# Two-layer recurrent block: the next tile's mixes inside the recurrence, the gate directly behind the group norm, the scalings and pair sums later

## The diff under test

- The next tile's difference, token mix, hidden product and tanh, and the mixes W, K and V all move into the recurrence of tile n, behind masks 7, 11, 13 and 15. The hidden product of tile p and its mixes leave the feed-forward part. The decay's hidden product is written to PT in place of PM.
- K's projection is whole, behind `wkv_summed` and the first half of mixes R and G. The transposes of the group norm follow it, before the decay product and the first half of V.
- VectorE gates as soon as the weighted rows are there; the second halves of mixes R and G, all seven levels of decay products (`scale_weights`) and K's first scaling stand behind the gate. R's first scaling stands behind both token mixes of the feed-forward part.
- R is projected whole behind `turn_c`; G is projected in the pieces (0, 1), (2,), (3,) with pair sums 0, 1 and 2 between and behind them, and all later pair sums stand one or two places earlier in the feed-forward part.
- ScalarE takes K, the decay, V and R in that new order. GpSimd adds XA to all five mixes in one run.

```diff
         FIRST_TURN = [[u[0] for u in TURNS].index(i) for i in ORDER]
         AHEAD = 12
-        ADD_W_AT = 16
-        MIX_AFTER_MASK = {9: F_V}
+        MIX_AFTER_MASK = {11: F_W, 13: F_K, 15: F_V}
         MIX_DONE = {F_W: 2, F_K: 4, F_V: 6, F_R: 9, F_G: 10}
-        NKEY = 3
         PR += [flat(XM)[:, h * BANK:(h + 1) * BANK] for h in range(2)]
...
                 o = halves(OE[:, :], 1 << (PAIR_LEVELS - 1))[1]
                 nc.gpsimd.tensor_tensor(o, o, RD[:, :].rearrange("p (k t) -> p k t", t=1 << (PAIR_LEVELS - 1)), ALU.add).then_inc(s["pairs_joined"], 1)
                 if ln is not None:
-                    for f in (F_V, F_R, F_G):
+                    for f in range(NF):
                         add_mix(m, f)
                 if ln is not None:
                     first_products(m, True, 0, AHEAD, p + 1 if lp is not None else m + 1)
-                    last_products(m, p, lp)
+                    last_products(m)
                 pool.wait_ge(s["ffn_gated"], (n + 1) * B)
                 xn = X[:, bass.ds(tau * XT, XT)]
                 nc.gpsimd.tensor_tensor(xn, xn, FGATE, ALU.add).then_inc(s["tiles_done"], 1)
-                if lp is not None:
-                    add_mix(p, F_K)
             for f in range(NF):
                 add_mix(0, f)
             first_products(0, False, 0, AHEAD)
-            last_products(0, 1, 0)
-            add_mix(1, F_K)
+            last_products(0)
             tiles(pool, tile)
...
                 copy_halves(n, 5)
                 copy_halves(n, 6)
                 for j in range(1, len(ORDER)):
+                    if nxt and j == 3:
+                        hidden_tanh(m)
                     take_kt(n, j)
                 if nxt:
                     decay_hidden_tanh(m)
-                if nxt:
-                    take_k(m)
                 act.wait_ge(s["gcentred"], n + 1)
                 nc.scalar.activation(flat(SQ), flat(XM), ACT.Square).then_inc(s["gsquared"], 1)
                 act.wait_ge(s["gvar_ready"], n + 1)
                 nc.scalar.activation(GSTD[:, :], GSTD[:, :], ACT.Sqrt, bias=EPS, scale=1.0 / HS).then_inc(s["gstd"], 1)
                 if nxt:
-                    take_decay(m, ln)
+                    take_k(m)
                 act.wait_ge(s["gback"], n + 1)
                 for g in range(G):
                                                 scale=VEC[:, l, V_GNW, g:g + 1], bias=VEC[:, l, V_GNB, g:g + 1])
                 last.then_inc(s["gweighted"], 1)
                 if nxt:
+                    take_decay(m, ln)
+                deviations(n + 3, 0, 2 * B if lp is not None else B)
+                if nxt:
                     take_v(m)
-                deviations(n + 3, 0, 2 * B if lp is not None else B)
+                weight_c(n, l)
                 if nxt:
                     take_r(m)
                     copy_halves(m, 0)
-                weight_c(n, l)
                 if nxt:
                     copy_halves(m, 1)
                 if lp is not None:
...
             def decay_hidden(m):
                 pe.wait_ge(s["mixed"], m * NF + F_W + 1)
-                pe.wait_ge(s["mix_scaled"], m * 2 * NF + 2 * F_V + 1)
                 x = MX[MXBUF[F_W]]
                 for g in range(G):
                     for b in range(B):
-                        last = nc.tensor.matmul(PM[b * DD:(b + 1) * DD, 0:T], DEC1[:, g, :], x[:, g, b, :], start=(g == 0), stop=(g == G - 1))
+                        last = nc.tensor.matmul(PT[b * DD:(b + 1) * DD, 0:T], DEC1[:, g, :], x[:, g, b, :], start=(g == 0), stop=(g == G - 1))
                 last.then_inc(s["dhid_ready"], 1)
...
                     pe.wait_ge(s["kt_copied"], n * 2 * len(ORDER) + 2 * j)
                     transposes(KB[ORDER[j] % 3], h, s["kt_ready"])
-            def key_columns(m, l, groups):
-                pe.wait_ge(s["kt_copied"], m * 2 * len(ORDER))
-                project(m, l, F_K, "Wk", PT, "k_ready", groups)
+            def key(m, l):
+                pe.wait_ge(s["dhid_tanh"], m + 1)
+                project(m, l, F_K, "Wk", PT, "k_ready")
             def turn_first_k(m):
...
                 m, p = n + 1, n + 2
                 nxt = ln is not None
-                if nxt:
-                    pe.wait_ge(s["mix_scaled"], m * 2 * NF + MIX_DONE[F_K])
-                else:
-                    pe.wait_ge(s["ffn_gated"], n * B)
+                pe.wait_ge(s["fr_gate"], n)
                 pe.wait_ge(s["kt_copied"], n * 2 * len(ORDER) + 2)
                 state_products(n, (0, 1, 2, 3))
                 pe.wait_ge(s["ffn_gated"], n * B)
                 turn_k(n, 2)
                 if nxt:
                     pe.wait_ge(s["kv_masked"], n * NTURN + 8)
-                    mix(m, F_V)
+                    hidden(m, ln)
                 pe.wait_ge(s["kv_masked"], n * NTURN + 10)
                 pe.wait_ge(s["kt_copied"], n * 2 * len(ORDER) + 6)
                 state_products(n, (10, 11))
                 turn_k(n, 3)
                 if nxt:
-                    decay_hidden(m)
+                    mix(m, F_W)
                 apply(n, (10, 11))
                 pe.wait_ge(s["kv_masked"], n * NTURN + 12)
                 state_products(n, (12, 13))
                 if nxt:
...
-                    key_columns(m, ln, (0,))
+                    mix(m, F_K)
                 pe.wait_ge(s["kv_masked"], n * NTURN + 14)
                 pe.wait_ge(s["kt_copied"], (n + 1) * 2 * len(ORDER))
                 state_products(n, (14, 15))
                 apply(n, (12, 13))
                 if nxt:
-                    key_columns(m, ln, (1,))
+                    decay_hidden(m)
+                    mix(m, F_V)
                 apply(n, (14, 15))
-                if nxt:
-                    key_columns(m, ln, (2,))
                 pe.wait_ge(s["pairs_joined"], n + 1)
                 if nxt:
                     pe.wait_ge(s["kv_masked"], (n + 1) * NTURN)
                     mix_r_g(m, 0)
-                    project(m, ln, F_K, "Wk", PT, "k_ready", range(NKEY, G))
+                    key(m, ln)
+                pe.wait_ge(s["gnormed"], n + 1)
+                for c in range(C):
+                    last = nc.tensor.transpose(PO[:, c * T:(c + 1) * T], flat(XM)[:, c * P:(c + 1) * P], IDENT)
+                last.then_inc(s["gback"], 1)
+                if nxt:
                     decay(m)
                     pe.wait_ge(s["k_copied"], m + 1)
                     project(m, ln, F_V, "Wv", PT, "v_ready", HALVES[0])
                     mix_r_g(m, 1)
-                    project(m, ln, F_V, "Wv", PT, "v_ready", HALVES[1])
-                pe.wait_ge(s["gnormed"], n + 1)
-                for c in range(C):
-                    last = nc.tensor.transpose(PO[:, c * T:(c + 1) * T], flat(XM)[:, c * P:(c + 1) * P], IDENT)
-                last.then_inc(s["gback"], 1)
-                if nxt:
-                    pe.wait_ge(s["decay_done"], m + 1)
-                    project(m, ln, F_R, "Wr", PM, "r_ready", HALVES[0])
                 pe.wait_ge(s["gated"], n + 1)
                 pe.wait_ge(w_loaded["Wo"], (l + 1) * 16)
                 by_rows(PO, XM, W["Wo"], s["wo_ready"])
                 if nxt:
-                    project(m, ln, F_R, "Wr", PM, "r_ready", HALVES[1])
-                if nxt:
+                    project(m, ln, F_V, "Wv", PT, "v_ready", HALVES[1])
                     pe.wait_ge(s["mix_scaled"], (m + 1) * 2 * NF)
                 turn_c(n)
                 if nxt:
+                    pe.wait_ge(s["decay_done"], m + 1)
+                    project(m, ln, F_R, "Wr", PM, "r_ready")
                     pe.wait_ge(s["v_copied"], m + 1)
-                    project(m, ln, F_G, "Wg", PT, "g_ready", HALVES[0])
+                    project(m, ln, F_G, "Wg", PT, "g_ready", (0, 1))
                     pe.wait_ge(s["r_copied"], m + 1)
                 if lp is not None:
                     turn_a(p)
                 if nxt:
-                    project(m, ln, F_G, "Wg", PT, "g_ready", HALVES[1])
                     pe.wait_ge(s["state_done"], m + ln + 1)
                     pe.wait_ge(s["weighted_c"], (n + 1) * 2)
                     sum_pairs(m, 0, 1)
+                    project(m, ln, F_G, "Wg", PT, "g_ready", (2,))
+                    sum_pairs(m, 1, 2)
+                    project(m, ln, F_G, "Wg", PT, "g_ready", (3,))
+                    sum_pairs(m, 2, 3)
                 pe.wait_ge(s["fk_in"], n + 1)
                 pe.wait_ge(w_loaded["Wfk"], (l + 1) * 16)
                 square(PO, W["Wfk"], MX[0], s["fk_ready"], HALVES[0])
                 if nxt:
-                    sum_pairs(m, 1, 2)
+                    sum_pairs(m, 3, 4)
                 square(PO, W["Wfk"], MX[0], s["fk_ready"], HALVES[1])
                 if nxt:
-                    sum_pairs(m, 2, 3)
+                    sum_pairs(m, 4, 5)
                 if lp is not None:
                     pe.wait_ge(s["weighted_a"], p + 1)
                 pe.wait_ge(s["fr_in"], n + 1)
```

(130 more changed lines are left out.)

## What the kernel has to compute

```python
xa = ln(x); sx = shift(xa) - xa
t = tanh((xa + sx * maa_x) @ maa_w1).reshape(B, L, 5, 32)
mw, mk, mv, mr, mg = einsum('blfd,fdc->blfc', t, maa_w2)      # the five mixes
xw, xk, xv, xr, xg = (xa + sx * (maa_f + m_f) for f in w, k, v, r, g)
w = exp(-exp(time_decay + tanh(xw @ decay_w1) @ decay_w2))    # decay
r, k, v = xr @ Wr.T, xk @ Wk.T, xv @ Wv.T
g = silu(xg @ Wg.T)
for every step l:                                             # state s per head
    a = k_l[:, None] * v_l[None, :]
    out_l = r_l @ (u * a + s);  s = a + w_l[:, None] * s
y = group_norm(out) * gn_w + gn_b
x = x + (y * g) @ Wo.T
xc = ln(x); sxc = shift(xc) - xc
rr = sigmoid((xc + sxc * fmaa_r) @ fWr.T)
kk = square(relu((xc + sxc * fmaa_k) @ fWk.T))
x = x + rr * (kk @ fWv.T)
```

## The kernel as it stood

| | |
|---|---|
| median of 3 runs | 992.37 us |
| profiled execution: own time | 990.62 us |
| its span in the trace | 988.8 us |
| mean granted TensorE clock | 0.932 |
| TensorE matmuls busy | 888.9 us, 90% of the span |
| VectorE busy | 645.3 us, 65% |
| ScalarE busy | 310.2 us, 31% |
| GpSimd busy | 297.8 us, 30% |

### Profiler output for the unedited kernel

One profiled execution on the slowest core, in us unless ns is written; L12 is line 12 of the kernel. 1 busy time (PEld: TensorE's weight loads), 2 busy tenths in 40 slices (PEclk: granted clock), 3 DMA queues, 4 the chain that ended last, 5 costly groups with the idle time before them and its releaser, 6 DMA issues. The chain is left out here.

```text
span 988.8 us, 15141 instructions
## 1 busy us (share of the span) xinstructions
PE 888.9 (90%) x5888; PEld 611.0 (62%) x5888; DVE 645.3 (65%) x1151; ACT 310.2 (31%) x494; POOL 297.8 (30%) x196
## 2 busy tenths in 40 slices
PE   3985799999999999999999999999999999978567
PEld 2673487746876487746866477745866478635433
DVE  3337944888458854788478864788458874778330
ACT  2043214432244214332244214332144314332101
POOL 0425401542034321542035331452025431351000
PEclk9696699989999899989999899999999899989769
DMA  9300000000000003200012000000000000000000
GB/s 346 135 1 0 1 2 1 1 1 0 0 0 0 0 3 128 86 1 1 1 43 69 30 32 1 1 1 22 0 0 0 0 23 2 1 0 23 1 0 22
DMA packets 4932, 24.13 MB, mean 24 GB/s; under 512 B 592, under 2 KB 1232, under 8 KB 2704
## 3 DMA queue, kind: packets, MB, share of 16 engines
q1 hardware_dynamic: 4880, 23.41, 6.4%
HBM read 21.31 MB, written 2.10 MB: 24 GB/s over the span
## 5 line engine op out<-in xcount | busy, mean ns | idle before, releaser
L295 POOL TENSOR_TENSOR PR<-RB,KB 128x512 f32<-128x512 f32 x80 | 97.5, 1230 | 110.4 <-PE EX L643 62.3
L263 POOL TENSOR_TENSOR MX<-MX,XA 128x1024 f32<-128x1024 f32 x32 | 69.3, 2176 | 202.4 <-DVE MX L949 168.5
L289 POOL TENSOR_TENSOR PR<-RB,KB 128x512 f32<-128x512 f32 x16 | 37.7, 2379 | 125.0 <-DVE SQ L902 90.9
L643 PE MATMUL EX<-PR,CONST 64*64 64x512 f32 (+1 forms) x352 | 61.5, 624 | 15.0 <-issue 8.8
L1081 DVE TENSOR_TENSOR ST<-EX,CONST 128x512 f32<-128x512 f32 x64 | 41.9, 687 | 49.5 <-PE EX L655 49.2
L538 PE MATMUL PO<-Wfv,KT 128*128 128x512 f32 x128 | 72.4, 708 | 0.0
L578 PE MATMUL PM<-TH,MAA 32*128 32x256 f32 x192 | 60.6, 470 | 10.8 <-DVE MX L936 9.9
L997 DVE TENSOR_TENSOR QB<-EX,VB 128x512 f32<-128x512 f32 x56 | 38.6, 689 | 41.8 <-PE EX L643 41.7
L520 PE MATMUL PO<-MX,Wfk 128*128 128x256 f32 x256 | 62.0, 398 | 4.2 <-DVE MX L916 4.2
L520 PE MATMUL PT<-MX,Wk 128*128 128x256 f32 x256 | 64.6, 398 | 0.0
L529 PE MATMUL PO<-Wo,XM 128*128 128x512 f32 x128 | 59.4, 618 | 4.0 <-DVE XM L1125 4.0
(11 more groups left out here) (136 smaller groups left out, 1773.6 us busy)
## 6 DMA issues: line engine op xcount, KB each, us to landing
Wk<-squares SPq DMA_DIRECT2D x2, 1024.0 KB, 7.3
Wv<-squares SPq DMA_DIRECT2D x2, 1024.0 KB, 9.2
Wr<-squares SPq DMA_DIRECT2D x2, 1024.0 KB, 8.1
Wg<-squares SPq DMA_DIRECT2D x2, 1024.0 KB, 9.7
Wo<-squares SPq DMA_DIRECT2D x2, 1024.0 KB, 11.4
Wfk<-squares SPq DMA_DIRECT2D x2, 1024.0 KB, 12.2
Wfr<-squares SPq DMA_DIRECT2D x2, 1024.0 KB, 13.2
Wfv<-squares SPq DMA_DIRECT2D x2, 1024.0 KB, 14.3
```

The costliest lines, as they stand in the source:

```text
L263: nc.gpsimd.tensor_tensor(mx[:, :, :, :], mx[:, :, :, :], XA[:, :, :, 1:T + 1], ALU.add).then_inc(s["mixed"], 1)
L289: nc.gpsimd.tensor_tensor(o[:, :], RB[0][:, k0:k0 + nb], KB[0][:, k0:k0 + nb], ALU.mult).then_inc(s["product_ready"], 1)
L295: nc.gpsimd.tensor_tensor(o[:, :].rearrange("p (k t s) -> p k t s", t=h, s=h), r.unsqueeze(3).broadcast_to(shape), k.unsqueeze(2).broadcas ...
L643: last = nc.tensor.matmul(EX[h][to:to + 64, j * BT:j * BT + wide], heads, PR[BUFFER[PAIRS[p][h]]][rows, lo_col:lo_col + wide], start=True, ...
```

## On the chip

Slower: a run takes 2.6% more time than it did.

The changed kernel took 1016.47 us, the median of 4 runs (1011.51 to 1023.79), against 991.87 us (990.33 to 992.55) beside it: 1.0256 times as long, with an interval of 1.0177 to 1.0335. It is 24.6 us slower.

The account below looks back on a forecast made before the run. TensorE was taken to bound the kernel, leaving its idle time and clock losses to change. The sum was 992 - 26 (mixes moved) + 13 (put back) - 2 (earlier gate), about 977 us, range 958 to 996 us.

Parts of the forecast that it names:

- TensorE bounds the kernel, and only idle time and clock can change: Whole kernel: matmuls busy 888.9 of 988.8 us, VectorE 645.3; only about 100 us idle and lower-clock losses can change.
- Mixes W and K out of the feed-forward part save 1.4 + 3 us in each of six tiles: Feed-forward part: removing the ping-pong over the mixes' bank saves wait and slowed matmuls, some 26 us before any comes back.
- The part put back: Recurrence: the ping-pong moves there, TensorE already waits 11.9 us for masks, VectorE gets more work; 13 us returns.
- The wait for the normalised rows stays at 11.0 us: TensorE's wait for normalised rows, 11.0 us in eight places, keeps half a projection as cover and stays about the same.
- The earlier gate is worth 2 us: Output projection can start sooner, but TensorE had other work there; gain perhaps 2 us in all.
- The step that failed: TensorE's list: the sum 992 - 26 + 13 - 2 has no term for moving projections and pair sums.
- The rival on the other side: Recurrence: token mix delays masks 8 and 9, some 3 us each of seven; later pair sums; 1003 us; slower 0.22.

## Afterwards

### Why the prediction was wrong

The prediction was about 977 us, 958 to 996, with a chance of 0.70 for faster. The change made the kernel 24.6 us slower, at 1016.5 us.

The main cause lies in two pairs of short copies on ScalarE that the change left where they were. For each level of the recurrence's tree, VectorE scales one half of R and K and ScalarE copies the other; the next level needs both. The copies of level 2 stood behind relu and square, and those of level 3 behind the sigmoid and V's transposes. The change put R's whole projection and more pair sums ahead of Wfk's product in TensorE's list, and relu needs that product. So relu started 28.0 us behind the weighting of the turned rows in place of 15.3, and the copies of level 2 at 30.0 in place of 17.3, while VectorE was ready for them at 27.0, as before. Each pass, VectorE waited 4.3 to 4.7 us and then 3.8 to 5.7 us for the two pairs (81.5 us in the whole run with smaller waits, where it was 1.2 us). TensorE's pair sums then waited 35.6 us for VectorE, where it was 0.8, with feed-forward products that did not need VectorE queued behind the waiting sum.

With only those copies put ahead of relu and of the sigmoid, the changed kernel took 963.9 us, 52.6 us less and 0.9721 times the kernel before. So the change with these copies moved is worth about 27 us, and leaving them cost about 53. The same edit on the kernel before made it 17.6 us slower, 1008.5 us: the copies' old place is not bad in itself, it is bad for this order. With only the second pair moved, the changed kernel took 997.6 us, so both pairs count.

Point by point:

- **TensorE bounds the kernel, and only idle time and clock can change.** Right. Its busy time was 888.9 us before and 888.3 after.
- **Mixes W and K out of the feed-forward part save 1.4 + 3 us in each of six tiles, and half comes back in the recurrence, 13 us.** TensorE's wait of 9.9 us between the two mixes is indeed gone. What the move is worth can't be read from the changed kernel. With the copies ahead the seven feed-forward parts took 359.8 us against 365.2 before, but R's whole projection now stands in them. The part put back was mis-sized: with the copies ahead the seven recurrences took 193.2 us against 193.8 before, in place of 13 more, and TensorE's wait for masks (VectorE's masking of the state products) fell, from 11.9 to 7.6 us in the changed kernel. Hidden product and mixes were as good a filler as K's projection.
- **The wait for the normalised rows stays at 11.0 us.** Wrong: 20.1 us. The seven decay products, put ahead of the residual, took 5.63 us in a chain, and the sum had no term for them. With them put back into the levels the wait was 10.9 us, but the kernel took 1039.9 us, 23 us more than with the change whole, as they then stand in VectorE's chain of levels.
- **The earlier gate is worth 2 us.** The stretch from group norm to turned rows became 15.3 us shorter in seven passes. That is mostly moved work (R's whole projection left it and three quarters of K's came in: a net quarter, about 2 us a pass by the 8.46 us of the whole one), not shown to be a gain of the gate, and no run tells the two apart.
- **The step that failed** is a term that the sum put at nothing: that projections and pair sums could be moved in TensorE's list without a price. I went by TensorE's waits and durations alone, and took the lists of VectorE and ScalarE as if they would follow. In its place the runs showed 35.6 us of waits of the pair sums, and 52.6 us that came back with the copies moved. For a changed order, each engine's list has to be walked against the new times of its neighbours. The change does not touch the two calls of the copies, so no changed line points at them, and before, level 2's copies were over 8 us early, so no row of waits did.
- **The rival on the other side** (1003 us: the token mix behind mask 7 delays masks 8 and 9, TensorE waits 3 us in each recurrence, and the feed-forward part is held by the pair sums) had the side, and the place in its last words. Its main mechanism did not come about: six of the seven recurrences took at most 0.3 us more, and TensorE waited less for masks.
- **A late R** was the other suspect. With V whole ahead of the output projection and R's first half behind it, VectorE's wait for R fell from 32.0 to 9.4 us, and the kernel took 1045.8 us, since the feed-forward part stayed as long and the stretch ahead of it grew. With the pair sums at their old places (1011.6 us) VectorE waited for the sums in place of the copies, 13.3 us in one pass.

Had the copies been moved too, 963.9 us would have lain inside the range, but not for the reasons given. Of the 27 us gained, 12.4 are in the stretch from group norm to turned rows, 7.8 ahead of the first group norm and 5.4 in the feed-forward part, and the 13 us put back did not come. As work moved between these stretches, no run gives each term its price.

What stays open: why the first recurrence ran at a granted clock of 0.80 in the profiled run of the changed kernel (34.9 us against 28.4). Its four runs fall into 1011.5 and 1011.8 us at a mean clock of 0.942, and 1021.1 and 1023.8 at 0.933 and 0.930. One such stretch, 6.5 us longer, would explain the better part of that gap; no run tested it. Even the faster pair is 2.0% over the kernel before.

### What to carry to other kernels

When work moves between places of one engine's list, walk the lists of the engines that feed it and that it feeds: an item that was early by 8 us has no row among the waits, and it can become the one that holds the chain. In these kernels short copies whose inputs were ready belonged ahead of a long wait for another engine's product, but not where their own inputs came later than what waited behind them: the same edit made one order 52.6 us faster and the other 17.6 us slower. Before a change that moves several things is dropped, adapt the items in neighbouring lists that it left alone, and measure again.

### What the runs showed of the hardware

VectorE's longest decay products took two and five times as long in their new place, where GpSimd adds XA to mixes R and G at the same time. The product of 128x256 took 420 ns before and 2045 ns there. Groups of the page by line and shape, of the kernel before and after:

```profile
L978 DVE TENSOR_TENSOR WT<-WT 128x256 f32<-128x256 f32 x8 | 3.4, 420 | 0.0
```

```profile
L938 DVE TENSOR_TENSOR WT<-WT 128x256 f32<-128x256 f32 x8 | 16.4, 2045 | 0.3
L938 DVE TENSOR_TENSOR WT<-WT 128x512 f32<-128x512 f32 x8 | 15.4, 1922 | 9.2 <-ACT WT L371 9.2
```

and GpSimd's timeline of the pass in which VectorE's seven products run from 399.41 to 405.04 us:

```profile
398.79 4.74 POOL L260 TENSOR_TENSOR MX<-MX,XA 128x1024 f32<-128x1024 f32 x2 [16.37 <-DVE MX L922]
```

All seven products were 20.9 us before and 40.1 after, in all tiles together: 19 us of VectorE, 2.4 a tile, that the diff does not show. Put back into the levels of the changed kernel they were as long, 40.7 us, with other sizes hit: 128x64 took 1081 ns, against 225. The first token mix of the feed-forward part went the other way, from 879 to 481 ns an instruction; GpSimd's first products ran beside it before (403.34 to 410.06 us, the mix at 407.32) and now start behind it (421.49, the mix at 414.47). The Trainium skill, "SBUF — State Buffer", section "Who interferes with whom", says that a VectorE instruction with two SBUF inputs contends with a GpSimd one that reads SBUF, and that the pair of ports which the two share is an exclusive lock. These numbers agree in kind, in both directions. No run moved GpSimd's additions alone, so the cause is read from the overlap and not shown.

A TensorE wait was dearer than its length here: in the changed kernel eight matmuls of Wfr took 3.70 us ahead of the 3.05 us wait for VectorE, at a granted clock of 1.00 (441.0 to 444.6 us), and the next eight took 5.39 us behind it, at a mean of 0.68 (448.8 to 454.1 us). With the two pairs of copies put ahead there was no wait in that place, and the eight in the same place took 3.70 us at 1.00. The mean granted clock of the whole feed-forward pass was 0.95 in the changed kernel (412 to 472 us) and 0.98 with the copies ahead (389 to 441 us).
